# A six-layer kernel on one core: a new routing order, the first norm in the tile phase, tiled divisors in the decay layer, rows on three bank pairs

**Trace summary.** One profiled execution on the slowest core, in us unless ns is written; L12 is line 12 of the kernel. 1 busy time (PEld: TensorE's weight loads), 2 busy tenths in 40 slices (PEclk: granted clock), 3 DMA queues, 4 the chain that ended last, 5 costly groups with the idle time before them and its releaser, 6 DMA issues.

```text
span 2056.9 us, 34004 instructions
## 1 busy us (share of the span) xinstructions
PE 1742.6 (85%) x13352; PEld 872.2 (42%) x13352; DVE 1245.6 (61%) x2046; ACT 832.7 (40%) x842; POOL 756.6 (37%) x789
## 2 busy tenths in 40 slices
PE   5076799745836989999988999999999999999986
PEld 3065455424723444555533333333333355555442
DVE  5733688452336556666766777777776567776630
ACT  5022222241300344445533555555555544544442
POOL 4735163242322355444433221222311144444433
PEclk8589799867967889999999999999999999999985
DMA  9568020014865465556543344334533356666611
GB/s 380 187 176 198 0 29 13 0 53 146 232 81 73 60 93 85 78 87 89 89 73 54 64 73 74 59 60 70 76 70 59 63 85 95 100 98 98 96 44 42
DMA packets 154062, 185.21 MB, mean 90 GB/s; under 512 B 22769, under 2 KB 124593, under 8 KB 151857
## 3 DMA queue, kind: packets, MB, share of 16 engines
q1 hardware_dynamic: 141616, 166.13, 42.2%
q0 software_dynamic: 12288, 16.92, 4.3%
HBM read 67.05 MB, written 38.86 MB: 51 GB/s over the span
## 4 chain that ended last, share of the span: by engine, by line
PE 56%; DVE 5%; DMA 3%; POOL 3%; issue 2%; SPq 1%; DVEq 1%; ACT 1%; POOLq 0%
PE pb L1099 14%; PE pb L1138 12%; PE pb L1115 9%; PE pb L1153 8%; PE pb L1157 5%; PE pb L1163 4%; DVE wdec L1280 4%; PE pb L1121 2%; DMA work<-recips 2%; PE pb L1086 1%; DVEq L128 1%; SPq L1423 1%; POOL x_sb L671 1%; ACT work L1260 1%; POOL work L1405 1%
## 5 line engine op out<-in xcount | busy, mean ns | idle before, releaser
L1280 DVE TENSOR_REDUCE wdec<-pb 128x2 f32<-128x1024 f32 (+2 forms) x640 | 635.7, 1010 | 321.9 <-PE pb L1121 175.4
L1260 ACT ACTIVATE work<-pb 128x2048 f32<-128x2048 f32 x320 | 546.0, 1706 | 469.5 <-PE pb L1099 469.5
L1099 PE MATMUL pb<-arena 17*128 17x512 f32 (+3 forms) x3072 | 351.6, 543 | 4.4 <-ACT work L1260 3.9
L1138 PE MATMUL pb<-work 128*32 128x512 f32 (+3 forms) x3072 | 326.0, 513 | 11.1 <-POOL work L1405 10.8
L1115 PE MATMUL pb<-arena 64*128 64x512 bf16 (+3 forms) x1536 | 252.9, 338 | 66.1 <-DVE wdec L1280 51.3
L1405 POOL TENSOR_SCALAR_AFFINE_SELECT work<-work 128x512 f32<-128x512 f32 x256 | 163.1, 655 | 339.3 <-ACT work L1260 339.3
L1394 POOL TENSOR_TENSOR work<-work 128x512 bf16<-128x512 f32 x96 | 114.2, 1189 | 357.2 <-DVE work L1291 357.2
L1115 PEld LDWEIGHTS pb<-arena 64*128 64x128 bf16 x1536 | 75.1, 94 | 351.1 <-DVE wdec L1280 234.3
L1099 PEld LDWEIGHTS pb<-arena 17*128 17x128 f32 x3072 | 131.0, 190 | 132.5 <-issue 63.7
L671 POOL DMA_INDIRECT x_sb<-result_dram,slot_of x64 | 102.8, 1607 | 119.3 <-DMA result_dram<-work 102.1
L1121 PE MATMUL pb<-mask,ident 64*128 64x128 bf16 x2048 | 142.5, 222 | 0.0
(11 more groups left out here) (183 smaller groups left out, 2124.4 us busy)
## 6 DMA issues: line engine op xcount, KB each, us to landing
arena<-work SPq DMA_DIRECT2D x576, 128.0 KB, 4.7
work<-recips SPq DMA_DIRECT2D x96, 256.0 KB
work<-sorted_dram SPq DMA_DIRECT2D x64, 260.0 KB, 3.2
result_dram<-work SPq DMA_DIRECT2D x64, 256.0 KB, 2.6
sorted_dram<-work SPq DMA_DIRECT2D x1, 8320.0 KB, 27.5
arena<-in_ffn_masks SPq DMA_DIRECT2D x8, 1024.0 KB, 30.0
x_sb<-in_x_in SPq DMA_DIRECT2D x8, 512.0 KB, 8.4
out_x<-x_sb SPq DMA_DIRECT2D x8, 512.0 KB, 3.7
```

Of the source, the lines that this page charges most:

```text
L1099: last = pe.matmul(pb[:, h, at:at + T - q0], k4[rows, i % 2, a, c * P:(c + 1) * P], q4[rows, i % 2, a, q0:T], start=True, stop=True)
L1138: last = pe.matmul(pb[32 * h:32 * h + 32, 6, q0:T], v_aug[:, i % 2, c, a % 2, e, :], probs[:, n % 2, h, at:at + T - q0], start=s == 0, sto ...
L1260: act.activation(probs[:, n % 2, :, 0:w], pb[:, 0:G, 0:w], ACT.Exp, scale=HD ** -0.5).then_inc(exp_done, 1)
L1280: last = dve.tensor_reduce(row_cols[:, :, i2, 4 * g + tt], pb[:, 4:6, at:at + w], AX_X, ALU.max)
```

**Timings so far.**

| | us |
|---|---|
| time, median of 3 | 2053.93 |
| the profiled execution: its time, its span | 2058.92, 2056.9 |
| TensorE (PE) busy | 1742.6 (85%) |
| VectorE (DVE) busy | 1245.6 (61%) |
| ScalarE (ACT) busy | 832.7 (40%) |
| GpSimd (POOL) busy | 756.6 (37%) |

**Task.**

```python
x = L0_attn_x                                                   # [8, 512, 256] f32
x = x + 0.5 * _L0_ffn_ref(_layernorm(x), ...)                   # routed FFN, 32 experts, top 1
x = x + _L0_attn_ref(_layernorm(x), ...)                        # decay attention
x = x + 0.5 * _L0_ffn_ref(_layernorm(x), ...)
x = x + 0.5 * _L1_ffn_ref(_layernorm(x), ...)                   # causal softmax attention
x = x + _L1_attn_ref(_layernorm(x), ...)                        # full softmax attention
x = x + 0.5 * _L1_ffn_ref(_layernorm(x), ...)

def _L0_ffn_ref(x, weight, scale, expert_masks, router_w):
    probs = softmax(einsum('bsd,ed->bse', x, router_w))
    top1_w, top1_idx = max(probs), argmax(probs)
    w_scaled = clip(round(weight / 0.5), -1, 1) * scale[:, None]
    # each token: (x @ (w_scaled * expert_masks[top1_idx]).T) * top1_w

def _L0_attn_ref(x, w_qkv, w_out, decay_param):                 # 16 heads of 16
    q, k, v = split(x @ w_qkv, 3)
    q, k = elu(q) + 1, elu(k) + 1
    decay = sigmoid(decay_param)
    running_kv, running_ksum = _decay_scan(k * v, decay), _decay_scan(k, decay)
    den = clip(sum(q * running_ksum, axis=-1, keepdims=True), 1e-6, None)
    return (q * running_kv / den) @ w_out
```

**Modification.** In `route`, group 0's choice and place are put at steps 2 and 4 of the loop over batches and group 1's choice at step 5, with ScalarE's and TensorE's parts at steps 2, 5 and 7; all eight expert-weight products go to VectorE, behind the last place. In `experts`, two batches instead of four are added back in the tile phase, and VectorE makes the statistics and the norm of batch 0 there, at tiles 54 and 61. The decay layer and the attention start with that norm, and add back batches 2 to 7 (4 to 7 before).

In the decay layer, the divisors are summed with the head matrix as the stationary operand, into four 32-partition column tiles; the transposes and ScalarE's copy of the divisors fall away, and they are spread from four row tiles in two halves. ScalarE, not VectorE, normalises item n. In the attention, item 0's rows go through three pairs of banks in turn, and two waits of TensorE's for memsets stand at their first users.

```diff
 # route, GpSimd
                     for r in range(NPAIRS):
-                        if load and r == NPAIRS - 1:
-                            pool.wait_ge(load.wq_ready, 1)
-                            load.expert_weights(pool, 6)
                         scatter(r)
 # route, VectorE
+                        if b == 2:
+                            choose(0)
                         if b == 4:
-                            choose(0)
-                    for r in range(NPAIRS):
-                        if r > 0:
-                            choose(r)
+                            place(0)
+                        if b == 5:
+                            choose(1)
+                    place(1)
+                    for r in range(2, NPAIRS):
+                        choose(r)
                         place(r)
-                        if load:
-                            for n in ((), (0, 1), (2, 3), (4, 5, 7))[r]:
-                                load.expert_weights(dve, n)
+                    if load:
+                        for n in range(8):
+                            load.expert_weights(dve, n)
 # route, TensorE (ScalarE's exponent is moved in the same way)
-                        if b == 5:
-                            ranks(0)
-                    for r in range(1, NPAIRS):
-                        ranks(r)
+                        if b in (2, 5, 7):
+                            ranks((2, 5, 7).index(b))
+                    ranks(NPAIRS - 1)
 # experts, VectorE, in the loop over tiles
+                        if n == 54:
+                            dve.wait_ge(added[0], 16 * TPB)
+                            norm_stats(dve, 0, mv_ready, rstd_ready)
+                        if n == 61:
+                            norm_apply(dve, 0, rstd_ready, xn_ready)
 # experts, GpSimd
-                    for r in range(2):
-                        last_slot = pool.to_reg((40 + 8 * r) * P - 1)
-                        for n in range(4):
-                            pool.wait_ge(y_stored[n], 16 * (5 + r))
-                        for b in (2 * r, 2 * r + 1):
-                            add_back(pool, b, last_slot, added, 40 + 8 * r)
-                    pool.wait_ge(added, 16 * 4 * TPB)
+                    last_slot = pool.to_reg(40 * P - 1)
+                    for n in range(4):
+                        pool.wait_ge(y_stored[n], 16 * 5)
+                    for b in range(2):
+                        add_back(pool, b, last_slot, added[b], 40)
+                    norm_rstd(pool, 0, mv_ready, rstd_ready)
+                    for b in range(2):
+                        pool.wait_ge(added[b], 16 * TPB)
 # decay layer, GpSimd
                         if n is not None:
-                            if 4 <= n + 1 < NBATCH:
+                            norm_rstd(pool, n, mv_ready, rstd_ready)
+                            if 2 <= n + 1 < NBATCH:
                                 add_back(pool, n + 1, last_slot, added[n + 1])
-                            norm_rstd(pool, n, mv_ready, rstd_ready)
 # decay layer, ScalarE
-                        if i is not None:
-                            act.wait_ge(turned_psum, i + 1)
-                            act.activation(rden_t[0:H, :], pb[0:H, 3, :], ACT.Copy).then_inc(turned_ready, 1)
+                        if n is not None:
+                            act.wait_ge(shift_ready, n)
+                            for t in range(TPB):
+                                act.activation(xn[:, t, :], x_sb[:, n * TPB + t, :], ACT.Identity, bias=shift[:, t:t + 1],
+                                               scale=rstd[:, t:t + 1]).then_inc(xn_ready, 1)
 # decay layer, TensorE
-                            for t in range(TPB):
-                                for c in range(KC):
-                                    at = t * H + c * (H // KC)
-                                    last = pe.matmul(pb[:, 2, at:at + H // KC], kt(run_k)[:, c, t * P:(t + 1) * P], heads,
-                                                     start=True, stop=True)
+                            for c in range(KC):
+                                for t in range(TPB):
+                                    last = pe.matmul(pb[32 * t:32 * t + 32, 2, 0:P], heads[:, c, :],
+                                                     kt(run_k)[:, c, t * P:(t + 1) * P], start=c == 0, stop=c == KC - 1)
                             last.then_inc(den_psum, 1)
...
-                        if i is not None:
-                            pe.wait_ge(rden_ready, i + 1)
-                            for t in range(TPB):
-                                last = pe.transpose(pb[0:H, 3, t * P:(t + 1) * P], den[:, t * H:(t + 1) * H], ident[:, :])
-                            last.then_inc(turned_psum, 1)
...
-                            pe.wait_ge(turned_ready, i + 1)
-                            for c in range(KC):
-                                last = pe.matmul(pb[:, c, :], spread[0:H, c, :], rden_t[0:H, :], start=True, stop=True)
+                            pe.wait_ge(rden_ready, i + 1)
+                            for half in range(2):
+                                if half == 1:
+                                    pe.wait_ge(half_spread, 2 * (i + 1))
+                                for c in range(KC):
+                                    for t in (2 * half, 2 * half + 1):
+                                        rows, at = slice(32 * t, 32 * t + 32), (2 * c + half) * P
+                                        last = pe.matmul(pb[:, t % 2, at:at + P], spread[rows, c, :], den[rows, :],
+                                                         start=True, stop=True)
+                                        if half == 0 and c == KC - 1:
+                                            last.then_inc(half_spread, 1)
                             last.then_inc(spread_psum, 1)
 # decay layer, VectorE
-                    norm_stats(dve, 0, mv_ready, rstd_ready)
-                    norm_apply(dve, 0, rstd_ready, xn_ready)
...
-                            dve.tensor_scalar(den, pb[:, 2, 0:TPB * H], 1e-6, None, ALU.max)
+                            dve.tensor_scalar(den, pb[:, 2, 0:P], 1e-6, None, ALU.max)
                             dve.drain()
                             dve.reciprocal(den, den).then_inc(rden_ready, 1)
+                        if n is not None:
+                            dve.wait_ge(rstd_ready, n + 1)
+                            dve.scalar_tensor_tensor(shift, mv[:, :, 0], -1.0, rstd[:, :], ALU.mult,
+                                                     ALU.mult).then_inc(shift_ready, 1)
...
-                        if n is not None:
-                            dve.wait_ge(xnT_psum, b + 1)
-                            norm_apply(dve, n, rstd_ready, xn_ready)
 # attention, TensorE
+            def row_bank(no):
+                return (4, 0, 2)[no % 3] if no < entries(0) else 4
...
-                        if no > 0:
+                        bank = row_bank(no)
+                        if no >= entries(0):
                             pe.wait_ge(row_read, no)
+                        elif no > 2:
+                            pe.wait_ge(row_read, no - 2)
...
-                                last = pe.matmul(pb[:, 4 + c, at:at + w], q64[half, j % 2, 2 * a + i2, tt * P:(tt + 1) * P],
+                                last = pe.matmul(pb[:, bank + c, at:at + w], q64[half, j % 2, 2 * a + i2, tt * P:(tt + 1) * P],
...
-                    pe.wait_ge(aug_set, 1)
-                    pe.wait_ge(ones_set, 1)
 # attention, VectorE and GpSimd: no statistics and norm of item 0, and
-                        if (a, s) == (1, 1) and 4 <= i + 5 < NBATCH:
+                        if (a, s) == (1, 1) and 2 <= i + 5 < NBATCH:
                             add_back(pool, i + 5, last_slot, added[i + 5])
```

More of the change, by code:

```diff
@@ L444, in _ @@
                             logits(b - 1)
-                        if b == 5:
-                            exponent(0)
-                    for r in range(1, NPAIRS):
-                        exponent(r)
+                        if b in (2, 5, 7):
+                            exponent((2, 5, 7).index(b))
+                    exponent(NPAIRS - 1)
                 @block.tensor
@@ L525, in experts @@
                 y_psum, y_ready, y_stored = sem("y_psum"), sem("y_ready"), [sem(f"y_stored{n}") for n in range(4)]
-                added = sem("added")
+                added = [sem(f"added{b}") for b in range(2)]
+                mv_ready, rstd_ready, xn_ready = sem("mv_ready"), sem("rstd_ready"), sem("xn_ready")
                 block = bc.enter_context(nc.Block())
@@ L688, in decay_attention @@
                 decay = carve(F)
-                heads = carve(H // KC)
+                heads = carve(KC * 32).rearrange("p (k h) -> p k h", k=KC)
                 spread = carve(KC * P).rearrange("p (k m) -> p k m", k=KC)
@@ L693, in decay_attention @@
                 kv, run_kv, run_k, qkv, mixed = carve(F), carve(F), carve(F), carve(F), carve(F)
```

(67 more changed lines are left out.)

**Forecast.** Six stages in a row with barriers, each summed by itself; routing set by GpSimd's scatters, decay steps by TensorE's chain. 14 + 7 + 10 + 9 + 16 + 10 = 66 us, so 1988 us, range 1968 to 2012.

**Outcome.** The edit saved 3.3% of the run time.

The changed kernel takes 1984.31 us (median of four, 1981.11 to 1993.43) against 2052.8 us before, a ratio of 0.9673 with a 95% interval of 0.9638 to 0.9709: 68.5 us less. The profiled execution took 1993.43 us, span 1991.7, and is the longest of the four; its mean granted clock is 0.915, that of the others 0.922 to 0.926.

| stage, and the mark that ends it | before, us | after, us | difference |
|---|---|---|---|
| first routing, to its last scatter | 102.09 | 87.28 | -14.8 |
| first tile phase, to the decay layer's first memset | 99.42 | 95.01 | -4.4 |
| decay layer's head, to its first product on GpSimd | 29.41 | 19.24 | -10.2 |
| decay layer's steps, to the second routing | 170.48 | 153.84 | -16.6 |
| second routing, to its last scatter | 74.11 | 67.21 | -6.9 |

A forecast was written before the change was run, and what follows sets the result against it.

The forecast's parts named there:

- Routing: Both routings: product pairs moved behind the last position, about 14 us in the first; earlier choosing and placing, about 7 in the second.
- Tile phases: End of each tile phase: eight add-backs fewer are 15 us, but the tiles end some 10 later: 5 us each.
- Decay layer's head: Start of the decay layer: with the norm made earlier, TensorE starts at once: 9 us.
- Decay steps: Eight decay steps: TensorE's chain shrinks until VectorE's own 18 us bounds the step of 20.7: about 2 us each, 16 us.
- Attention's head: Start of the attention, where VectorE waits 25.8 us for row tiles: three bank pairs should remove some 10 us.
- the norm which leaves the start gains nothing: Attention's start: no gain from the norm made ahead, since eight add-backs now stand on GpSimd ahead of item 0's subtractions.
- The rest: Long causal and full items after 700 us, where TensorE is over 90% busy: left as they are.

**Why the prediction was right.**

**The main cause.** The kernel became 68.5 us faster because in every stage ahead of the attention's steady part the chain of work that ends last got shorter. These stages, called the front, took 76.2 us less by the two traces. The decay layer gave 26.8 us of it: the first norm was made ahead, and in each step TensorE's divisors got shorter and VectorE's norm went to ScalarE. The attention's head gave 17.2 (the first norm ahead, rows through three pairs of banks), the first routing 14.8 and the second 6.9 (GpSimd's scatters start earlier and wait less), the two tile phases 10.5 (eight add-backs fewer in each).

**Routing, forecast 14 and 7 us: 14.8 and 6.9.** The forecast put the whole of the first on the expert-weight products that stood ahead of the last places, and nothing on the earlier choosing and placing, which it named for the second routing only. This step failed. With the products alone put back among the places the last scatter came 6.5 us later, not 14. The other 8.3 us separate that kernel from the one before, and in this stage the two differ only in when groups are chosen and placed: GpSimd's waits of 3.65, 1.24 and 1.78 us ahead of the last three groups become 0.35 us at most. The sum was right by luck, the shares were not. In the second routing the first scatter starts 8.7 us sooner, and a longer wait ahead of the second group (2.50 us instead of 0.57) takes 1.9 of it back.

**Tile phases, forecast 5 us each: 4.4 and 6.1.** GpSimd waits 12.11 us for the barrier after the first, where its add-backs ended it before. The norm among the tiles costs nothing that shows: with it put back at the two heads the phases took 94.9 and 93.3 us, with it 95.0 and 94.2. Traces of kernels with the same code here show 93.9 to 97.9 and 93.1 to 95.6 us, so one trace gives such a gain to some 2 us either way.

**Decay layer's head, forecast 9 us: 10.2.** With the first item's norm alone put back at both heads, the first product on GpSimd came 28.4 us after the layer's start instead of 19.2.

**Decay steps, forecast 16 us: 16.6.** The forecast was that TensorE's chain of divisors, transposes and spreading sets the step of 20.7 us, and that VectorE's own 18 us bound it once this chain is shorter. With the old divisors put back alone the steps took 20.3 us or more but for the last (19.6), where the changed kernel needs 17.9 to 19.1, and the time was 2002.03 us. The forecast had no term for the norm that goes from VectorE to ScalarE. The runs show that neither part suffices: from the first product to the last the new divisors alone bring 7.7 us, ScalarE's norm alone 2.8, both 17.5. With the norm put back on VectorE the step is 19.8 to 19.9, and VectorE is busy for 17.7 us of it; in the changed kernel it is busy for 16.6 of 18.7. The Trainium skill's page "TensorEngine Tiling (Array Packing)", section "Theoretical Speedup", gives up to a factor of four for a small dimension of at most 32; the divisors' 1.92 us became 0.64 here, a factor of 3.0, with the operands also swapped, and the spreading's 1.98 us became 1.52, a factor of 1.3.

**Attention's head, forecast 10 us: 17.2. Here a step failed.** The rows on three bank pairs were forecast at 10 us and gave 10.2 from the first row maximum to the first scores (55.8 to 45.6), and with one pair put back alone this way grew to 58.2. The step that failed is that the norm which leaves the start gains nothing, because eight add-backs now stand on GpSimd ahead of item 0's subtractions. The stage's first memset, TensorE's first transposes and the first row maximum, before and then after:

```profile
575.82 0.95 POOL L1365 MEMSET work<- 128x1024 f32 x1 [4.53 <-POOLq L118]
585.08 1.09 PE L1086 MATMUL pb<-ident,xn 128*128 128x128 f32 x4 [17.33 <-DVE xn L1335]
614.64 1.23 DVE L1280 TENSOR_REDUCE wdec<-pb 128x2 f32<-128x1024 f32 x1 [13.07 <-PE pb L1121]
...
516.76 0.95 POOL L1396 MEMSET work<- 128x1024 f32 x1 [11.11 <-POOLq L118]
517.10 1.09 PE L1108 MATMUL pb<-ident,xn 128*128 128x128 f32 x4 [4.40 <-DVEq L1295]
548.59 1.23 DVE L1311 TENSOR_REDUCE wdec<-pb 128x2 f32<-128x1024 f32 x1 [15.32 <-PE pb L1148]
```

TensorE starts 0.3 us after the memset instead of 9.3, and the first row maximum came 7.0 us sooner (38.8 to 31.8 us). With the norm alone put back it came 8.9 us later. The add-backs cost 1.7 us: with four of the eight batches added in the tile phases again, none stood there, and the first row maximum came 1.7 us sooner. 8.9 less 1.7 is 7.2, near the 7.0 of the two traces. They do stretch the issue of item 0's sixteen transfers from 10.72 to 17.30 us, but TensorE waits for these transfers to land, and its first product of the rows follows the last issue by 5.1 us instead of 9.6. The forecast took the delay of the subtractions for the whole path, and overlooked that the norm stands ahead of it and that the landing behind it takes most of it up.

**The rest, forecast unchanged: 11.0 us longer in the profiled execution.** This is the attention's steady part, most of its 24 items; the forecast left it as it was. It hid the surplus above: the front saved 76.2 us, 10.2 more than the 66 forecast, and the medians differ by only 68.5. So that 66 came so near to 68.5 is in part luck. Counted from one item's end to the next, the seventh and eighth item took 77.1 and 71.5 us where they took 71.9 and 68.9, and the last three 123.0 instead of 112.7; those in between agree within 1.1 us. The stretches around the seventh item after: their length, the busy time of TensorE, its weight loads, VectorE, ScalarE and GpSimd, then the granted clock, the DMA share and GB/s:

```profile
970.00:980.00 10.00, 7.45 (x58) 3.12 (x58) 8.22 (x15) 3.07 (x4) 5.23 (x6) 1.00 0.12 14
980.00:990.00 10.00, 7.41 (x40) 3.62 (x40) 5.31 (x5) 3.67 (x4) 1.88 (x3) 0.72 0.88 122
990.00:1000.00 10.00, 7.91 (x32) 3.28 (x30) 6.86 (x9) 2.24 (x3) 3.54 (x5) 0.59 0.34 63
```

and the same before:

```profile
1060.00:1070.00 10.00, 6.91 (x58) 2.89 (x60) 8.01 (x14) 3.16 (x3) 4.48 (x5) 1.00 0.55 81
1070.00:1080.00 10.00, 8.68 (x48) 3.69 (x40) 5.72 (x9) 3.55 (x4) 1.57 (x3) 0.66 0.59 79
1080.00:1090.00 10.00, 5.34 (x46) 1.95 (x44) 7.42 (x7) 3.09 (x3) 4.35 (x5) 1.00 0.41 63
```

In both, TensorE was busy for 6.8 to 8.1 of 10 us in the two stretches ahead of the fall, with waits for VectorE's row maxima, and then was granted less; at 0.59 it runs mostly at the lower of its two levels, 1.2 GHz. Before, the clock is back at 1.00 ten microseconds later and dips once more, to 0.83; after the change it stays under 1.00 for about 50. The code of this part is the same. Over the eight traces of this case the rest goes with its granted clock: 1393.4 us (the changed kernel) and 1391.5 at 0.95, 1381.3 to 1385.7 (with 1382.4 before) at 0.96, 1379.0 and 1378.7 at 0.97. Of the seven kernels with the change five thus have a rest no more than 4 us longer than before, and the kernel with the first item's norm put back has a front 16.0 us longer and yet the ratio 0.9668. So the rest follows the clock of the single execution. The seventh item alone took 71.9 us before, 72.0 in the kernel with only the products put back, whose attention is the changed kernel's, and 76.7 to 82.5 in the other six kernels with the change; whether the change makes its dip more frequent stays open, as there is one trace of before.

**What to carry to other kernels.**

Sum a change stage by stage between the barriers, and look in each for the second chain that closes the gap: here TensorE's and VectorE's chains in a step were so close that shortening one alone gave 7.7 or 2.8 us where both gave 17.5. Where a queue drains work that another engine feeds, feed it early and keep everything else off the feeder until the last item is handed over. Read parts of 1% from stages in the trace where the whole time moves by as much with the clock.

**What the runs showed of the hardware.**

Beside VectorE's elementwise products in SBUF (eight of 2.2 us each after the change), a scatter that GpSimd issues takes twice as long or more: 2.62 us for the first and 1.89 to 1.90 for the seven others, instead of 0.97. The other way round, while GpSimd made its own product (4.50 us), VectorE's product of 256 columns took 5.49 us before, where the others take 0.43. The Trainium skill's page "SBUF — State Buffer", section "Who interferes with whom", has a VectorE instruction with two inputs in SBUF contend with a GpSimd instruction that reads SBUF; for the two products the trace agrees, with these numbers. That the scatter is slowed in the same way is not shown; it is back at 0.97 us once the products end.

The add-backs in the decay layer took up to 3.42 us beside VectorE's scans and products, where they take 1.55 in the tile phase. The layer is hardly longer for it: it took 173.1 us, and 172.6 with the add-backs of batches 2 and 3 moved out of it into the tile phase.
